# W_out and a third of W_in split into high and low parts inside the attention stage, and new orders of the last part

### What is the reference?

```python
x = query                                            # [2, 1024, 512]
x = x + attn_a(layernorm(x))                         # first attention
x = x + ffn(layernorm(x))                            # 8 experts of 16, top 2
x = x + attn_b(layernorm(x), ln_w, ln_b, W_in, b_in, W_out, b_out)
x = x + ffn(layernorm(x))

def attn_a(x):
    q, k = rotary(x @ Wq), rotary(x @ Wk)            # 16 heads, two halves each
    a1, a2 = causal softmax attention of either half over v = x @ Wv
    a = irfft((rfft(a1) - lam * rfft(a2)) * gauss)   # low-pass over the tokens
    a = a * rsqrt(mean(a * a) + EPS) * rms_weight * (1 - LAMBDA_INIT)
    return a @ Wout

def attn_b(x):
    Q, K, V = split((layernorm(x) * ln_w + ln_b) @ W_in + b_in)
    A = sum over tokens of K / norm(K) * V           # K and Q with rotary halves
    return (A * Q) @ W_out + b_out + x
```

### What was edited?

The low parts and high parts of `Wout` and of the K third of `W_in` get places of their own that share memory with operands of the attention that are no longer used by then. Loads of these weights are issued two sets earlier. VectorE scales `Wout` in set 5, ScalarE rounds it in set 6, GpSimd makes its low part; in set 7 ScalarE rounds the K third (`wkh`), VectorE subtracts (`wkl`). In the tail, the first tile's output product runs in two parts (three chunks of channels, then the last one), and the lists of all engines are new. The remaining hunks rename operands and counts accordingly.

```diff
@@ -129,6 +129,10 @@
         self.headsum = sb("headsum", [P, P])
+        with ExitStack() as first:
+            self.q0, self.k0, self.q2, self.k2 = (first.enter_context(nc.sbuf_tensor(name, [P, GH, T], BF16))
+                                                  for name in ("q0", "k0", "q2", "k2"))
+        self.wkh, self.wkl, self.woh, self.wol = (sb(name, [P, KC, E], F32R) for name in ("wkh", "wkl", "woh", "wol"))
         self.oT = self.q[:].rearrange("p a e -> p (a e)")
...
@@ -800,6 +806,9 @@
                 use(s + k, (name, g - 1, int(k in TURN_AT[1::2])))
+        for kind, found in WEIGHTS_AT.get(n, {}).items():
+            for c, later in enumerate(found):
+                put(s + later, (kind, n, c))
         if n in TURNED_IN:
@@ -832,6 +841,8 @@
+WEIGHTS_AT = {5: {"fold": (10, 14, 18, 22)}, 6: {"woh": (16, 21, 26, 31), "wol": (18, 23, 28, 33)},
+              7: {"wkh": (24, 25, 26, 27), "wkl": (25, 26, 27, 28)}}
 FLIP_AT, LAST_OUT = 31, -1
...
@@ -978,12 +989,12 @@
                     sp.wait_ge(s_out_of, 16 * NSTORE * (NG - AHEAD))
-                for c in range(KC):
-                    sp.dma_start(win[c], a["W_in"].rearrange("(c p) n -> c p n", p=P)[c]).then_inc(s_ahead, 16)
                 sp.dma_start(wo, a["Wout"].rearrange("(c p) n -> p c n", p=P)).then_inc(s_ahead, 16)
...
                                  a["rms_weight"].rearrange("(p o) -> p o", o=1)).then_inc(s_ahead, 16)
+                for c in range(KC):
+                    sp.dma_start(win[c], a["W_in"].rearrange("(c p) n -> c p n", p=P)[c]).then_inc(s_ahead, 16)
                 for name, src in (("lnw", "ln_w"), ("lnb", "ln_b")):
@@ -997,7 +1008,7 @@
                     store(AHEAD + i // 2, i % 2)
-                if n == SETS - 2:
+                if n == SETS - 4:
                     weights_ahead()
@@ -1222,15 +1233,20 @@
                     swap(x, u)
+                elif kind == "fold":
+                    if u == 0:
+                        dve.wait_ge(s_ahead, 16 * (KC + 1 + GH + 2))
+                    nc.vector.tensor_scalar(wo[:, u], wo[:, u], small["rms"][:], 1.0 - LAMBDA_INIT, ALU.mult, ALU.mult)\
+                        .then_inc(s_fold, 1)
+                elif kind == "wkl":
+                    dve.wait_ge(s_high, KC + u + 1)
+                    nc.vector.scalar_tensor_tensor(wkl[:, u], win[u][:, E:2 * E], small["lnw"][:, u:u + 1],
+                                                   wkh[:, u].bitcast(F32), ALU.mult, ALU.subtract)
                 elif kind == "evac":
...
                         square(*x[1:])
-            dve.wait_ge(s_ahead, 16 * (KC + 1 + GH + 2))
-            for c in range(KC):
-                nc.vector.tensor_scalar(wo[:, c], wo[:, c], small["rms"][:], 1.0 - LAMBDA_INIT, ALU.mult, ALU.mult)\
-                    .then_inc(s_fold, 1)
             output(dve, nc.vector, SETS - 1, 1)
@@ -1341,6 +1357,16 @@
                     cast(*x)
+                elif kind == "woh":
+                    if u == 0:
+                        act.wait_ge(s_pv, NV * (SETS - 2))
+                    act.wait_ge(s_fold, u + 1)
+                    nc.scalar.copy(woh[:, u], wo[:, u]).then_inc(s_high, 1)
+                elif kind == "wkh":
+                    if u == 0:
+                        act.wait_ge(s_pv, NV * (SETS - 1))
+                    nc.scalar.activation(wkh[:, u], win[u][:, E:2 * E], ACT.Copy, scale=small["lnw"][:, u:u + 1])\
+                        .then_inc(s_high, 1)
                 elif kind == "evac":
@@ -1418,6 +1444,9 @@
                         add(x, u)
+                elif kind == "wol":
+                    pool.wait_ge(s_high, u + 1)
+                    nc.gpsimd.tensor_tensor(wol[:, u], wo[:, u], woh[:, u].bitcast(F32), ALU.subtract)
                 elif kind == "rotate":
@@ -1582,9 +1611,9 @@
-PREP = {'pe': "turn low00 low10 low01 low11 square0 bias0 bias1 bias2 bias3 square1", 'dve': "lw0 wol0 lw9 lw7 wol1 lw1 lnbb lw11 fix0 lw2 wol2 wol3 lw5 fix1 newton0 newton1 rest newton2 newton3 addb", 'act': "onb onat woh0 woh1 hw9 hw3 hw7 hw2 woh2 hw0 hw1 woh3 filt0 filt1 root0 hw10 root1 round table", 'pool': "hw5 hw11 hw8 hw4 start hw6"}
-LOW_AT = {0: (6, 8, 3), 1: (4, 10), 2: ()}
-ORDER = {'pe': ("k out h2 turnx down0 outt gat down oproj up v", "out turnx oh h2 gat outt down0 down up k oq oproj v", "turnx oh oprod h2 turnl downl gat down up k oproj v cols oq"), 'dve': ("rest addx lw sum top stats norm tri norm2 gate keep", "addx htl ohtl top rest kv sum stats kadd gate norm norm2 qadd vadd keep", "aql htl addx top gatel sum stats ohtl kadd norm gate norm2 kv keep qadd vadd acol lowout"), 'act': ("round n1t gat uph exps grown", "n1t hth gat ohth round exps sq grown", "n1t hth ohth n1tl expsl gat wout exps sq qt grown aqh"), 'pool': ("rstd rr", "rstd summed rr krot keep", "rstd keep rr krot summed qrot")}
+PREP = {'pe': "turn low00 low10 low01 low11 square0 bias0 bias1 bias2 square1 bias3 first", 'dve': "lnbb lw5 first lw2 fix0 lw11 fix1 lw6 newton0 newton1 addb newton2 lw9 rest newton3", 'act': "hw2 onb first onat hw9 filt0 hw11 filt1 root0 root1 round table", 'pool': "hw3 hw5 hw6 hw8 hw0 start"}
+LOW_AT = {0: (0, 8), 1: (3,), 2: ()}
+ORDER = {'pe': ("down0 h2 out turnx gat outt v up k oproj down", "out turnx h2 oh down0 gat down up outt k oproj v oq", "oh h2 oprod turnl gat turnx cols down downl up k oproj v oq"), 'dve': ("rest addx tri sum norm stats top norm2 lw keep gate", "addx htl top ohtl sum norm kv rest qadd stats kadd gate norm2 vadd keep", "aql htl addx top gatel sum kv stats norm gate ohtl norm2 kadd keep qadd vadd lowout acol"), 'act': ("round n1t gat exps grown uph", "round n1t ohth hth gat exps grown sq", "n1tl expsl wout hth gat n1t ohth exps sq qt aqh grown"), 'pool': ("rstd rr", "rstd summed keep rr krot", "rr summed krot qrot keep rstd")}
@@ -1613,8 +1642,9 @@
         win, wo, wout, grown = w["win"], w["wo"], w["wout"], w["grown"]
-        woh, wol = sb("woh", [P, KC, E], F32R), sb("wol", [P, KC, E], F32R)
-        winh, winl = sb("winh", [P, KC, 3 * E], F32R), sb("winl", [P, KC, 3 * E], F32R)
+        woh, wol = late.woh, late.wol
+        winh, winl = ([sb(f"w{x}{n}", [P, KC, E], F32R) if x != "k" else kept for x in "qkv"]
+                      for n, kept in (("h", late.wkh), ("l", late.wkl)))
         wouth, woutl = woh, wol
...
@@ -1713,7 +1743,7 @@
             sp.dma_start(bin_[:], bias_scr.rearrange("n o e -> o (n e)").broadcast_to([P, 3 * E])).then_inc(s_bin, 16)
-            sp.wait_ge(s_wl, 3 * KC)
+            sp.wait_ge(s_wl, 2 * KC)
             for n in range(NROPED):
...
@@ -1832,15 +1862,16 @@
-            def attention_out(t):
-
-                if t == 0:
-                    pe.wait_ge(s_wol, KC)
-                pe.wait_ge(s_aTl, t + 1)
+            def attention_out(t, groups=range(KC)):
+
+                pe.wait_ge(s_aTl, t + 2 if groups.stop == KC else 1)
                 if t >= 1:
                     pe.wait_ge(ex.s_x, t)
-                product(bw, aTh[:, t % 2].rearrange("p c t -> p (c t)"), aTl[:, t % 2].rearrange("p c t -> p (c t)"),
-                        woh, wol, 0).then_inc(s_w, 1)
+                for c in groups:
+                    for n, (x, y) in enumerate(((aTh, woh), (aTl, woh), (aTh, wol))):
+                        mm = mmul(bw[:], x[:, t % 2, c], y[:, c], start=(c == 0 and n == 0), stop=(c == KC - 1 and n == 2))
+                if groups.stop == KC:
+                    mm.then_inc(s_w, 1)
@@ -1851,6 +1882,8 @@
                     half_square(int(n))
+                elif name == "first":
+                    attention_out(0, range(KC - 1))
                 else:
@@ -1863,7 +1896,7 @@
                     elif name == "out":
-                        attention_out(s)
+                        attention_out(s, range(KC - 1, KC) if s == 0 else range(KC))
                     elif name == "h2":
...
@@ -1903,10 +1934,12 @@
                             pe.wait_ge(s_ohTl, OWN_PROJECT_AT.index(s) + 1)
-                            product(tq, ohTh, ohTl, winh, winl, 0).then_inc(s_q, 1)
+                            product(tq, ohTh, ohTl, winh[0], winl[0]).then_inc(s_q, 1)
                     elif name == "v":
                         if 0 <= t < NT:
-                            if t >= 1:
+                            if t == 0:
+                                pe.wait_ge(s_wl, 2 * KC)
+                            else:
                                 pe.wait_ge(s_vb, t)
@@ -1920,13 +1953,13 @@
-            def rest_a(t):
-
-                dve.wait_ge(s_aTh, t + 1)
+            def rest_a(t, groups=slice(0, KC)):
+
+                dve.wait_ge(s_aTh, t + 2 if groups.stop == KC else 1)
                 if t >= 2:
                     dve.wait_ge(s_w, t - 1)
-                vec.tensor_tensor(aTl[:, t % 2], ys[:, :, t * P:(t + 1) * P], aTh[:, t % 2].bitcast(F32), ALU.subtract)\
-                    .then_inc(s_aTl, 1)
+                vec.tensor_tensor(aTl[:, t % 2, groups], ys[:, groups, t * P:(t + 1) * P],
```

(51 more changed lines are left out.)

### What does the profiler show before the change?

How to read it: one execution, slowest core, us unless ns; L and a number is a source line. 1 busy time by engine, 2 the same in 40 slices (tenths; PEclk the granted TensorE clock), 3 DMA queues, 4 the chain that set the end, 5 groups by cost and what they waited for, 6 DMA issues and landing times. The chain is left out here.

```text
span 575.7 us, 9666 instructions; the slowest of 8 cores (569.1 to 575.7 us)
## 1 busy us (share of the span) xinstructions
PE 504.2 (88%) x3696; PEld 289.9 (50%) x3696; DVE 432.5 (75%) x631; ACT 301.9 (52%) x460; POOL 361.2 (63%) x253
## 2 busy tenths in 40 slices
PE   2899899798989999699999899999766899999875
PEld 1788666423434444234454345443425577866653
DVE  5984576788989778779778886866079889988545
ACT  2463222575776767567767667589562323332211
POOL 2231188599899999996588672896230146666620
PEclk9999899799999999889999999999997999999878
DMA  8847903701600905201808500000121910100001
GB/s 230 267 143 206 218 1 128 184 1 28 157 1 2 237 2 110 74 1 59 180 1 226 180 1 2 1 1 1 53 58 43 289 35 20 37 1 1 1 0 36
DMA packets 30163, 46.29 MB, mean 80 GB/s; under 512 B 5315, under 2 KB 17347, under 8 KB 30118
## 3 DMA queue, kind: packets, MB, share of 16 engines
q1 hardware_dynamic: 28822, 43.46, 27.3%
q10 hardware_dynamic: 1296, 2.23, 1.2%
HBM read 33.61 MB, written 12.06 MB: 79 GB/s over the span
## 5 line engine op out<-in xcount | busy, mean ns | idle before, releaser
L703 DVE TENSOR_REDUCE nm<-score 128x2 f32<-128x1024 f32 (+3 forms) x140 | 151.4, 1112 | 34.6 <-PE score L682 21.3
L1325 ACT ACTIVATE plain<-score 128x1024 f32<-128x1024 f32 (+1 forms) x112 | 97.8, 901 | 35.0 <-PE score L1115 18.1
L1379 POOL TENSOR_TENSOR base<-base,plain 128x2048 f32<-128x2048 f32 x22 | 99.6, 4528 | 13.4 <-PE acc L1135 9.1
L1115 PE MATMUL score<-q,k 98*128 98x512 bf16 (+7 forms) x384 | 89.9, 335 | 7.3 <-DVE nm L703 4.2
L1177 DVE TENSOR_TENSOR base<-base,plain 128x1536 f32<-128x1536 f32 (+1 forms) x30 | 64.4, 2147 | 9.8 <-ACT plain L1325 4.5
L1325 ACT ACTIVATE base<-score 128x1024 f32<-128x1024 f32 x48 | 48.7, 1026 | 18.5 <-PE score L1121 12.0
L682 PE MATMUL score<-k,q 48*128 48x512 bf16 (+3 forms) x336 | 49.0, 332 | 6.5 <-DVE nm L703 3.6
L1135 PE MATMUL acc<-plain,vg 128*32 128x512 f32 (+3 forms) x576 | 51.1, 464 | 2.2 <-ACT plain L1325 2.2
L1115 PEld LDWEIGHTS score<-q,k 112*128 112x128 bf16 (+1 forms) x384 | 27.7, 99 | 47.0 <-DVE nm L703 19.3
L682 PEld LDWEIGHTS score<-k,q 48*128 48x128 bf16 x336 | 13.7, 93 | 48.3 <-issue 19.7
L1481 POOL TENSOR_TENSOR m_rstd<-m_rstd,m_half 128x1 f32<-128x1 f32 x10 | 6.4, 636 | 49.2 <-DVE m_rstd L1477 49.2
(11 more groups left out here) (302 smaller groups left out, 1195.5 us busy)
## 6 DMA issues: line engine op xcount, KB each, us to landing
q<-piece_scratch SPq DMA_DIRECT2D x32, 192.0 KB, 4.2
k<-piece_scratch SPq DMA_DIRECT2D x32, 192.0 KB, 6.0
piece_scratch<-n_pieces SPq DMA_DIRECT2D x12, 256.0 KB, 3.5
piece_scratch<-raws SPq DMA_DIRECT2D x6, 512.0 KB, 4.8
raws<-in_W_in SPq DMA_DIRECT2D x4, 768.0 KB, 10.7
q<-in_query SPq DMA_DIRECT2D x8, 256.0 KB, 6.2
v_scratch<-ys ACTq DMA_DIRECT2D x8, 256.0 KB, 4.2
vg<-v_scratch SPq DMA_DIRECT2D x4, 512.0 KB, 6.8
```

The costliest lines, as they stand in the source:

```text
L703: return vec.tensor_reduce(out, src, AX.X, ALU.max, negate=True)
L1115: mm = nc.tensor.matmul(banks[x][:, y], kst[n % SLOTS][c, place_, j * P:(j + 1) * P], qst[n % SLOTS][c, place_, h * HALF + t0:(h + 1) * HA ...
L1325: nc.scalar.activation(tile_of(n, v)[:, heads[0]:heads[-1] + 1, t0:HALF].rearrange("p (b a) t -> p b a t", a=each), score[k % RING][:, :, ...
L1379: nc.gpsimd.tensor_tensor(total, total, tile_of(n, v)[:, :, t0:HALF], ALU.add)\
```

### How fast was the old version?

| | |
|---|---|
| time, median of 2 runs | 579.02 us (578.83 to 579.22) |
| profiled execution | 577.52 us, span of the slowest core 575.7 us |
| spans of the 8 cores | 569.1 to 575.7 us |
| busy share | PE 88%, VectorE 75%, ScalarE 52%, GpSimd 63% |
| attention ends, tail begins | about 413 us |

### What did the forecast say?

Bounds: TensorE in the attention's last part, one chain of single operations at its end and the tail's beginning, and the steady steps' orders. Terms +1 +3.3 -3.0 -1.5 -1.5, nearly -2 us, gave 577 us, range 571.5 to 581.5.

### Faster or slower?

The kernel now needs 2.1% more time.

The changed kernel takes 589.9 us against 578.4 us: a ratio of 1.0213, 95% interval 1.0188 to 1.0238. It is slower, by about 2.1%; whether by more than 2%, the interval leaves open. The forecast was 577 us. In some executions the cores of one die show a lower granted clock and the time is longer, which the ratios leave out and the medians of the time do not, so the ratios are the figures to compare.

The account below looks back on a forecast made before the run.

Parts of the forecast that it names:

- the new orders of the steady steps: Tail, steady steps: the new lists were allowed a gain of 1.5 us.
- the work on `Wout`: Attention: scaling, rounding and subtraction fall into TensorE's stretch and may delay exponentials and sums a little; 1 us allowed.
- the K third's split: Attention's end: four roundings (2.56 us) and a subtraction (0.69) start the last output scaling and the tail about 3.3 us later.
- the tail's first sum: Tail's beginning: TensorE's waits of 1.29 and 1.32 us go and a bias group moves; first sum wins some 3.0 us.
- the forecast's own delay: Attention's end: the last scaling of the output, and with it the tail, was to start about 3.3 us later.
- subtractions off the path: Tail, behind the first sum: of 2.07 us of subtractions some 1.5 leave the path, as the first norm goes ahead.
- strongest way to a slower kernel: Whole kernel: steady steps gain nothing and the attention's insertions cost 3 us instead of 1, for 581 us; no own chance.

### Why was the prediction wrong?

A tile's "first sum" below is its x plus the attention's output product; tiles 0 to 7 come first, then the core's own tiles. The tail's steps have three sets of lists: for its first steps, for the steady ones, and for the last ones (step 8 and later). The main cause of the slowdown is the new order of the last steps, behind tile 7's first sum: 6.6 of some 12 us (5.4 up to the own tile's first sum, 1.2 from there to the end). With only these lists put back the kernel took 585.0 us instead of 589.9. Two smaller causes are the split of the K third of `W_in` into a high and a low part at the attention's end (3.3 us) and the scaling of `Wout` among VectorE's maxima in the attention's set 5 (2.0 us on three cores, 3.5 on five). With all three put right the time was 578.8 us, a ratio of 1.0021 (0.9990 to 1.0053) to the kernel before.

- The prediction allowed 1.5 us of gain for the new orders of the steady steps, and put the new order of the last steps at nothing. This step failed most. It was an allowance from no row. Tiles 3 to 7, where the steps are steady, lost 0.5 us, at a granted clock of 1.00 in both kernels. In the last steps the order set the end: for tile 7 the key-value product stands ahead of the statistics and the key's sum behind the second norm, so GpSimd's rotations and the inverse roots behind them come later. The second norm ended 5.4 us behind the expert sum instead of 4.1, and tile 7's expert sum to the own tile's first sum took 32.85 us instead of 29.93. With VectorE's and GpSimd's lists of these steps put back it took 29.74. TensorE's list, with the second norm's turn ahead of the expert layer, and ScalarE's cost the rest: with those two put back the last stretch fell from 16.41 to 15.14 us.
- Part of that loss came through TensorE's clock, which the prediction did not price. From tile 7's expert sum to the own tile's first sum it was 0.76 to 0.84 as changed (32.8 us on four cores at 0.79, 35.3 to 35.5 on three at 0.76), 0.84 to 0.89 before, and 0.89 on all eight cores with VectorE's and GpSimd's lists back; from there to the end 0.78 to 0.90 as changed, and 1.00 on five cores before and on all eight with TensorE's and ScalarE's lists back. How much of the 6.6 us is the waits and how much the clock behind them was not separated.
- The prediction let the attention pay 1 us for the work on `Wout`. The size failed, since the wrong stretch was read. In the stretch that was read, 36 us of set 6, TensorE is busy 35.62 and VectorE 24.07. But the scaling stands in set 5, where VectorE works nearly without a gap on the maxima of TensorE's scores. Set 5 rose from 35.25 us to 37.2 on three cores and to 38.7 to 38.9 on five, where the mean granted clock was 0.96. With the scaling moved to a gap of VectorE in set 6 it was 35.25 again on every core, and the time fell by 2.1 us. ScalarE's rounding and GpSimd's subtraction, in set 6, cost nothing there (41.42 us against 41.68).
- The prediction let the K third's split put the tail off by about 3.3 us, since its roundings stand behind the last reciprocal and its subtractions ahead of the last scaling. Right: from the last exponential to the tail's first transpose 8.25 rose to 11.51 us, and fell to 8.24 when the split was put ahead of the last numerator.
- The prediction let the tail's first sum come 3.0 us sooner after the tail's begin. The waits of 1.29 and 1.32 us that it took off TensorE are gone, but the gain was 0.8 us. The sum left out TensorE's clock. Behind the forecast's own delay the engine idled 6.36 us instead of 3.1, and the first 8 us behind were granted 0.64 to 0.73 of its clock, a mean of the two levels of 1.2 and 2.4 GHz. With the split put ahead of the last numerator, the idle time was 3.09 us, the clock 1.00 on six cores of eight, and the gain 3.1 us (26.32 to 23.22). With all three causes put right it was 1.4 us, at a clock of 0.79 on five cores, so a wait of this length leaves the clock open. The kernel before had 0.79 too, on six cores, so at a like clock in these 8 us the gain was 1.4 us and not 3.0. The Trainium skill, "TensorE: Matmul & The Clock Gate", section "What's actually happening", says that throttled is the default state and activity releases it; the rows agree in that every core was below full clock behind 6.36 us of rest.
- The prediction let subtractions off the path give 1.5 us in the first steps. This failed: first sum 0 to 3 became 0.5 us longer, and 1.2 to 1.6 longer in the two kernels whose wait at the tail's begin was short again. TensorE's clock over this stretch was 0.83 to 0.91 on all cores of these three kernels, against 1.00 before. The rows show where: TensorE waits 5.16 us in both kernels for the subtraction that completes tile 0's operands. Before, all 12 matmuls of tile 0's product ran behind this wait, 7 to 10 of them slow (0.63 us each), and tile 1's at 0.39. As changed nine run ahead of it, so only three stand behind it, and 6 to 12 of tile 1's were still slow. That the clock alone gives the time back was not tried.

The prediction's strongest way to a slower kernel, steady steps without gain and 3 us in the attention, gave 581 us; it had no term for an order that makes the end later, nor for the clock, and the range ended at 581.5.

### What carries over to other kernels?

Work moved off a busy stretch has to be priced in the engine's list at the very place where it lands: behind the last reciprocal it cost 3.3 us, among maxima 2.0 to 3.5, and nothing in places where the engine had been waiting. Orders made for the steady steps have to be read again for the last ones, where no other tile fills the waits: follow one tile from its sum to its next product over all engines, and see what now stands ahead of each link. An allowance that rests on no row should widen the range in both directions.

### What was not expected of the hardware?

- A delay can cost TensorE twice. Behind a wait of 6.36 us the tail's first 8 us ran at a mean granted clock of 0.63 to 0.74 on all 40 cores of the five kernels profiled with it, and in the changed kernel the first sum came 25.49 us behind the tail's begin. Behind one of 3.1 us the clock was 1.00 on 9 of 24 cores, 0.79 on 13 and 0.62 to 0.63 on 2; of the two changed kernels among them, the same stretch took 23.2 us at 1.00, 24.9 at 0.79 and 26.1 to 26.2 at 0.62 to 0.63.
- The same VectorE operation takes very different times beside GpSimd's work. One scaling of 128x512 took 0.42 us in the gap of set 6 (1.67 for four), where GpSimd had only two small operations of 0.44 and 0.33 us, and up to 1.35 in set 5, while GpSimd added. The last key-value product took 1.75 us beside GpSimd's `m_own_res`, and an earlier one 0.74 with GpSimd not working (511.39). The Trainium skill, "SBUF — State Buffer", section "SBUF: two separate sides", says that GpSimd shares a port pair with a VectorE operation that reads two SBUF inputs or runs in a two-port mode, as an exclusive lock, so that the later one waits for the other's whole instruction. The product reads two such inputs, and its rows agree in kind: it started 0.40 us into `m_own_res` and ended 0.56 us behind it. The rows of the product:

```profile
556.03 1.59 POOL L2310 TENSOR_TENSOR m_own_res<-raws,m_own_res 128x512 f32<-128x512 f32 x1
...
511.39 0.74 DVE L2151 SCALAR_TENSOR_TENSOR m_v<-m_k,m_rinv,m_v 128x512 f32<-128x512 f32 x1
...
556.43 1.75 DVE L2151 SCALAR_TENSOR_TENSOR m_v<-m_k,m_rinv,m_v 128x512 f32<-128x512 f32 x1
```
